# Projecting the last token group's value sums, beta and query sums as one narrow product and spreading the rows by DMA, with new queue orders

**Profile.** One profiled execution on the slowest core, in us unless ns is written; L12 is line 12 of the kernel. 1 busy time (PEld: TensorE's weight loads), 2 busy tenths in 40 slices (PEclk: granted clock), 3 DMA queues, 4 the chain that ended last, 5 costly groups with the idle time before them and its releaser, 6 DMA issues.

```text
span 83.0 us, 1825 instructions; the slowest of 8 cores (81.7 to 83.0 us)
## 1 busy us (share of the span) xinstructions
PE 77.3 (93%) x584; PEld 71.9 (87%) x584; DVE 54.6 (66%) x263; ACT 40.1 (48%) x93; POOL 27.1 (33%) x47
## 2 busy tenths in 40 slices
PE   4996999989998999899999999999999999999960
PEld 4995989747985898799999999999999999999950
DVE  0155798896099547999536165889695777657580
ACT  4303474796886999587897979910200000000000
POOL 5030122839986599990483004000000000000000
PEclk9999999999999999999999999999999999999999
DMA  0978997000000000000000000000020000200003
GB/s 14 155 139 227 381 375 292 16 0 0 0 0 0 0 12 0 0 4 0 0 0 0 0 12 0 0 0 0 0 71 0 0 0 0 95 0 12 0 1 94
DMA packets 2026, 3.94 MB, mean 47 GB/s; under 512 B 352, under 2 KB 1504, under 8 KB 1760
## 3 DMA queue, kind: packets, MB, share of 16 engines
q1 hardware_dynamic: 1872, 3.81, 15.8%
q10 hardware_dynamic: 144, 0.01, 0.1%
HBM read 3.29 MB, written 0.52 MB: 46 GB/s over the span
## 4 chain that ended last, share of the span: by engine, by line
PE 67%; DVE 11%; ACT 8%; DMA 7%; issue 3%; SPq 1%; DVEq 0%
PE down_ps L1263 32%; DMA attn_in<-in_attn 7%; PE up_ps L1250 7%; PE up_ps L1247 7%; PE up_ps L1248 6%; PE up_ps L1243 2%; PE ps L1096 2%; PE up_ps L1100 2%; DVE x_tm L844 2%; PE ps L1230 2%; DVE h_lo L715 2%; DVE x_tm L707 2%; ACT n_tm L482 2%; DVE bn_all L636 1%; ACT hidden_cm L541 1%
## 5 line engine op out<-in xcount | busy, mean ns | idle before, releaser
L1263 PEld LDWEIGHTS down_ps<-w_gated,hidden_cm 128*128 128x128 f32 x248 | 28.4, 192 | 0.3
L1263 PE MATMUL down_ps<-w_gated,hidden_cm 128*128 128x128 f32 x248 | 28.5, 275 | 0.0
L541 ACT ACTIVATE hidden_cm<-up_ps 128x384 f32<-128x384 f32 (+1 forms) x48 | 20.4, 455 | 8.7 <-PE up_ps L1250 7.2
L844 DVE SCALAR_TENSOR_TENSOR x_tm<-down_ps,comb_tm,x_tm 128x128 f32<-128x128 f32 x62 | 18.2, 345 | 6.9 <-PE down_ps L1263 6.8
L1247 PE MATMUL up_ps<-h_hi,w_hi 128*128 128x384 f32 (+1 forms) x40 | 14.6, 365 | 0.0
L1250 PE MATMUL up_ps<-h_lo,w_hi 128*128 128x384 f32 (+1 forms) x40 | 13.1, 328 | 0.3 <-DVE h_lo L715 0.3
L1248 PE MATMUL up_ps<-h_hi,w_lo 128*128 128x384 f32 (+1 forms) x40 | 13.0, 325 | 0.0
L383 POOL TENSOR_TENSOR r<-mv,minus_half 128x3 f32<-128x3 f32 (+1 forms) x6 | 4.8, 805 | 11.3 <-DVE mv L645 11.3
L1106 PE MATMUL down_ps<-warm 128*128 128x128 bf16 x80 | 7.2, 260 | 1.0 <-DVE warm L928 1.0
L1250 PEld LDWEIGHTS up_ps<-h_lo,w_hi 128*128 128x128 f32 x40 | 7.5, 188 | 0.6 <-DVE h_lo L715 0.6
L1247 PEld LDWEIGHTS up_ps<-h_hi,w_hi 128*128 128x128 f32 x40 | 7.5, 188 | 0.6 <-ACT hidden_cm L541 0.2
(11 more groups left out here) (138 smaller groups left out, 101.5 us busy)
## 6 DMA issues: line engine op xcount, KB each, us to landing
w<-in_w1T SPq DMA_DIRECT2D x1, 1024.0 KB, 9.0
w<-in_w2T SPq DMA_DIRECT2D x1, 1024.0 KB, 12.0
x_tm<-in_x SPq DMA_DIRECT2D x2, 192.0 KB, 6.4
attn_in<-in_attn SPq DMA_DIRECT2D x1, 264.0 KB, 5.9
wmod_sb<-in_wmod SPq DMA_DIRECT2D x1, 256.0 KB, 6.5
out<-x_tm SPq DMA_DIRECT2D x1, 192.0 KB, 1.9
out<-x_tm SPq DMA_DIRECT2D x3, 64.0 KB, 1.7
x_tm<-in_x SPq DMA_DIRECT2D x1, 128.0 KB, 3.1
```

Of the source, the lines that this page charges most:

```text
L541: nc.scalar.activation(hidden_of(g, e)[:, f], src, ACT.Gelu).then_inc(gelu_done, 1)
L844: ins = nc.vector.scalar_tensor_tensor(out=x2_tm[:, at], in0=down_bank(g, e, t), scalar=comb_tm[:, g.first_tile + t, e:e + 1], in1=x2_tm[: ...
L1263: ins = nc.tensor.matmul(down_bank(g, e, t), hidden_of(g, e)[:, f, tile(t)], w2_gated[:, e, f, :], start=f == 0, stop=f == 1)
```

**Starting point.**

| what | us |
|---|---|
| time, median of 3 (84.64 to 84.77) | 84.67 |
| the profiled execution: its own time | 84.8 |
| its span on the slowest core, core 5 (cores 81.7 to 83.0) | 83.0 |
| TensorE (PE) busy in the span | 77.3 (93%) |
| VectorE (DVE) busy | 54.6 (66%) |
| ScalarE (ACT) busy | 40.1 (48%) |
| share of the chain that ended last: PE 67%, DVE 11%, ACT 8%, DMA 7% | |
| group C on ACT: vsum_cm, beta_tanh, beta_cm, 128x384 each | 0.58, 0.58, 0.60 |
| group C on DVE: kv_cm, scan, o_cm | 0.62, 1.02, 0.62 |

**Computes.**

```python
vsum = v.sum(-1)                                  # one number per token and head
def step(h, inp):
    q_t, k_t, vsum_t, beta_t = inp                # beta: one number per token and head
    h = h * beta_t[..., None, None]
    h = h + (k_t * vsum_t[..., None])[:, :, None, :]
    o_t = jnp.einsum('bhj,bhjk->bhk', q_t, h)     # all rows of h are equal: only sum(q_t) counts
...
beta = sigmoid(x @ Wbeta + b_beta)
y = x + o @ Wo + b_o                              # then layernorm, gate ga, residual
...
hid = gelu(einsum('nc,efc->enf', rn, w1))         # 8 experts, 256 hidden channels each
y = einsum('enf,ecf->enc', hid, w2)
out = einsum('enc,ne->nc', y, comb)               # comb: softmax weights of the top 2
```

**Modification.** For group C the three repeated products become one product with 80 weight columns: 16 value sums at partition 0, 16 query sums at 32, 16 beta weights at 64. ScalarE brings the rows to SBUF, and three DMAs inside SBUF copy each row to the 8 partitions of its head. Two one-column products work out their bias ahead of time (`bias_narrow`). Keys are projected as before, into another bank. The order of all four engine queues is new, and the numbers of `keep_warm` products differ (80 before, 79 after). Semaphore declarations, GpSimd's queue and the rear parts of the long queue lists are left out here.

```diff
@@ -87,7 +87,7 @@
             return up_ps[:, 2] if g is A else ps0
 
         def k_bank(g):
-            return down_ps[:, 1] if g is A else ps1
+            return (down_ps[:, 1], ps1, ps0)[g.k]
 
         def q_bank(g):
             return up_ps[:, 0] if g is A else ps0
@@ -114,7 +114,13 @@
 
         BETA, V, Q = range(3)
         made_w = sb("made_w", [P, 3, P])
-        head_sums = sb("head_sums", [P, 2, HEADS])
+        ROWS = 32
+        of_heads = {"v": slice(0, HEADS), "q": slice(ROWS, ROWS + HEADS), "beta": slice(2 * ROWS, 2 * ROWS + HEADS)}
+        VQ, NARROW = slice(0, ROWS + HEADS), slice(0, 2 * ROWS + HEADS)
+        narrow_w = sb("narrow_w", [P, 2 * ROWS + HEADS])
+        first_of_head = sb("first_of_head", [P, 2 * ROWS + HEADS])
+        minus_b_beta = sb("minus_b_beta", [P, 1])
+        narrow_bias = sb("narrow_bias", [P, 1])
         OF_K, OF_V, OF_Q = range(3)
         minus_bias_part = sb("minus_bias_part", [P, 3])
         half_b_beta = sb("half_b_beta", [P, 1])
@@ -149,6 +155,8 @@
         h_cm = sb("h_cm", [P, SEQ])
         beta_tanh = sb("beta_tanh", [P, SEQ])
         beta_cm = sb("beta_cm", [P, SEQ])
+        narrow_cm = sb("narrow_cm", [P, C.n])
+        q_cm = sb("q_cm", [P, C.n])
         vsum_cm = sb("vsum_cm", [P, SEQ])
         kv_cm = sb("kv_cm", [P, SEQ])
         state_cm = sb("state_cm", [P, SEQ])
...
@@ -336,6 +355,15 @@
             sp.dma_start(w1[:], w1T).then_inc(w1_loaded, 16)
             sp.dma_start(w2[:], w2T).then_inc(w2_loaded, 16)
 
+            def spread_heads(which, ready, dst):
+                sp.wait_ge(ready, 1)
+                src = narrow_cm[of_heads[which], :].rearrange("h (o n) -> h o n", o=1)
+                sp.dma_start(dst, src.broadcast_to([HEADS, HEAD, C.n])).then_inc(spread[which], 16)
+
+            spread_heads("v", vq_done, vsum_cm[:, C.tok])
+            spread_heads("beta", narrow_beta_done, beta_cm[:, C.tok])
+            spread_heads("q", vq_done, q_cm[:])
+
             def store(g):
                 sp.wait_ge(added, nth(g, E, E))
                 sp.dma_start(out[:, g.tok], x2_tm[:, g.tok]).then_inc(stored, 16)
@@ -367,6 +395,12 @@
                            allow_small_or_imprecise_dtypes=True).then_inc(consts, 1)
             nc.gpsimd.memset(mean_w[:], 1.0 / P).then_inc(consts, 1)
             nc.gpsimd.memset(routed[:, :, MEAN:], 1.0 / P).then_inc(consts, 1)
+            nc.gpsimd.memset(narrow_w[:], 0.0).then_inc(narrow_zero, 1)
+            nc.gpsimd.memset(first_of_head[:], 0.0).then_inc(narrow_zero, 1)
+            pool.wait_ge(narrow_zero, 2)
+            nc.gpsimd.affine_select(out=first_of_head[:, of_heads["beta"]], in_=first_of_head[:, of_heads["beta"]],
+                                    compare_op=ALU.not_equal, fill=1.0, base=0, pattern=[[-HEAD, HEADS]],
+                                    channel_multiplier=1).then_inc(first_set, 1)
             pool.wait_ge(consts, 5)
 
             def rstd(ln, g):
...
@@ -507,6 +541,23 @@
                 nc.scalar.activation(beta_cm[:, g.tok], beta_tanh[:, g.tok], ACT.Identity, scale=0.5, bias=half[:])\
                     .then_inc(beta_done, 1)
 
+            def narrow_vq():
+                act.wait_ge(narrow_ps_done, 1)
+                act.wait_ge(narrow_bias_done, 1)
+                nc.scalar.activation(narrow_cm[VQ, :], ps1[VQ, 0:C.n], ACT.Identity, bias=narrow_bias[VQ])\
+                    .then_inc(vq_done, 1)
+
+            def narrow_beta_root():
+                act.wait_ge(narrow_ps_done, 1)
+                act.wait_ge(narrow_bias_done, 1)
+                nc.scalar.activation(beta_tanh[of_heads["beta"], C.tok], ps1[of_heads["beta"], 0:C.n], ACT.Tanh,
+                                     scale=0.5, bias=narrow_bias[of_heads["beta"]]).then_inc(narrow_tanh_done, 1)
+
+            def narrow_beta():
+                act.wait_ge(narrow_tanh_done, 1)
+                nc.scalar.activation(narrow_cm[of_heads["beta"], :], beta_tanh[of_heads["beta"], C.tok],
+                                     ACT.Identity, scale=0.5, bias=half[of_heads["beta"]]).then_inc(narrow_beta_done, 1)
+
             def modulate_h2(g):
 
                 act.wait_ge(n2_turned, nth(g))
@@ -547,48 +598,48 @@
             vsum(A)
             beta(A)
             normalize("1", B)
+            copy_rows()
             modulate_h(B)
-            copy_rows()
             beta_root(B)
             vsum(B)
             beta(B)
+            round_w1(0)
+            round_w1(1)
+            modulate_h2(A)
+            round_h2(A)
+            gelu(A, 0, 0)
             normalize("1", C)
-            round_w1(0)
-            modulate_h2(A)
-            round_w1(1)
-            gelu(A, 0, 0)
+            gelu(A, 0, 1)
             center_h2(A)
-            gelu(A, 0, 1)
-            round_h2(A)
             gelu(A, 1, 0)
             gelu(A, 1, 1)
             gelu(A, 2, 0)
+            gelu(A, 2, 1)
             modulate_h(C)
+            gelu(A, 3, 0)
             round_w1(2)
-            gelu(A, 2, 1)
-            gelu(A, 3, 0)
-            vsum(C)
             gelu(A, 3, 1)
             gelu(A, 4, 0)
-            beta_root(C)
+            narrow_beta_root()
+            narrow_vq()
+            narrow_beta()
+            normalize("2", B)
             gelu(A, 4, 1)
             gelu(A, 5, 0)
             gelu(A, 5, 1)
...
...
@@ -665,14 +716,20 @@
             def key_value(g):
 
                 dve.wait_ge(k_ps_done, nth(g))
-                dve.wait_ge(vsum_done, nth(g))
+                if g is C:
+                    dve.wait_ge(spread["v"], 16)
+                else:
+                    dve.wait_ge(vsum_done, nth(g))
                 dve.wait_ge(bias_part_done, 2)
                 nc.vector.scalar_tensor_tensor(out=kv_cm[:, g.tok], in0=k_bank(g)[:, 0:g.n],
                                                scalar=minus_bias_part[:, OF_K:OF_K + 1], in1=vsum_cm[:, g.tok],
                                                op0=ALU.add, op1=ALU.mult).then_inc(kv_done, 1)
 
             def scan(g):
-                dve.wait_ge(beta_done, nth(g))
+                if g is C:
+                    dve.wait_ge(spread["beta"], 16)
+                else:
+                    dve.wait_ge(beta_done, nth(g))
                 dve.wait_ge(kv_done, nth(g))
                 if g.k:
                     dve.wait_ge(scan_done, g.k)
@@ -682,11 +739,16 @@
 
             def read_state(g):
                 dve.wait_ge(scan_done, nth(g))
-                dve.wait_ge(q_ps_done, nth(g))
-                dve.wait_ge(bias_part_done, 3)
-                nc.vector.scalar_tensor_tensor(out=o_cm[:, g.tok], in0=q_bank(g)[:, 0:g.n],
-                                               scalar=minus_bias_part[:, OF_Q:OF_Q + 1], in1=state_cm[:, g.tok],
-                                               op0=ALU.add, op1=ALU.mult).then_inc(o_done, 1)
+                if g is C:
+                    dve.wait_ge(spread["q"], 16)
+                    ins = nc.vector.tensor_tensor(o_cm[:, g.tok], q_cm[:], state_cm[:, g.tok], ALU.mult)
+                else:
+                    dve.wait_ge(q_ps_done, nth(g))
+                    dve.wait_ge(bias_part_done, 3)
+                    ins = nc.vector.scalar_tensor_tensor(out=o_cm[:, g.tok], in0=q_bank(g)[:, 0:g.n],
+                                                         scalar=minus_bias_part[:, OF_Q:OF_Q + 1], in1=state_cm[:, g.tok],
+                                                         op0=ALU.add, op1=ALU.mult)
+                ins.then_inc(o_done, 1)
 
             def center_z(g):
 
@@ -866,12 +928,30 @@
 
             def sum_heads(n):
                 dve.wait_ge(attn_loaded, 16)
-                nc.vector.tensor_reduce(head_sums[:, n, :], by_head((wv, wq)[n]), AX_X, ALU.add)\
+                dve.wait_ge(narrow_zero, 1)
+                nc.vector.tensor_reduce(narrow_w[:, of_heads["vq"[n]]], by_head((wv, wq)[n]), AX_X, ALU.add)\
                     .then_inc(head_sums_done, 1)
 
             def repeat_heads(n):
                 dve.wait_ge(head_sums_done, n + 1)
-                nc.vector.tensor_copy(by_head(made_w[:, (V, Q)[n]]), repeated(head_sums[:, n, :])).then_inc(made_w_done, 1)
+                nc.vector.tensor_copy(by_head(made_w[:, (V, Q)[n]]), repeated(narrow_w[:, of_heads["vq"[n]]]))\
+                    .then_inc(made_w_done, 1)
+
+            def narrow_beta_w():
+                dve.wait_ge(attn_loaded, 16)
+                dve.wait_ge(narrow_zero, 1)
+                nc.vector.tensor_copy(narrow_w[:, of_heads["beta"]], wbeta).then_inc(narrow_w_done, 1)
+
+            def negate_b_beta():
+                dve.wait_ge(small_loaded, 16)
+                nc.vector.tensor_scalar(minus_b_beta[:], col("b_beta"), -1.0, None, ALU.mult)\
+                    .then_inc(minus_b_beta_done, 1)
+
+            def shift_narrow():
+                dve.wait_ge(narrow_bias_ps_done, 1)
+                nc.vector.tensor_scalar(narrow_bias[VQ], ps1[VQ, 2:3], -1.0, None, ALU.mult)
```

(206 more changed lines are left out.)

61 lines of the change are left out of this document (18 added, 43 removed).

**Effect.** New time over old: 1.026, so slower.

| | us |
|---|---|
| time after, median of 4 (86.30 to 87.35) | 87.05 |
| before, median of 4 beside it (84.64 to 84.87) | 84.72 |
| ratio, 95% interval | 1.026 (1.019 to 1.033) |
| span of the slowest core: before, after | 83.0, 85.2 |
| median span of the cores: before, after | 82.7, 84.3 |

The change makes the kernel 2.3 us slower. The median core loses 1.65 us and the slowest 2.2 us: the slowest core now ends 0.9 us behind the median one, where before it was 0.35 us, so part of the loss lies on single cores (spans before 81.7 to 83.0, after 83.8 to 85.2).

What follows compares the result with a forecast made beforehand. TensorE was taken to bound the kernel: 0.70 us from products and 0.6 to 0.9 from switches, less about 0.2 for bias products and 0.1 to 0.3 on VectorE, net 1.0 to 1.4 less: 83.6 us, range 82.9 to 84.6.

Steps and rivals of the forecast that it cites:

- the sum of 1.0 to 1.4 us: Whole kernel: net time saved after TensorE savings of 0.70 and 0.6 to 0.9 us, less added bias products and VectorE pieces.
- A product fewer is TensorE time at the end: TensorE queue, group C: two fewer products give 0.70 us, fewer switches 0.6 to 0.9, coming off the kernel's end.
- shorter waits of 0.22 and 0.33 us: TensorE near group B: both waits may shrink, as the second residual comes earlier and B's products follow a reordered ScalarE.
- Each spread takes 2 us, the last rows land at 30.7: Group C's DMAs inside SBUF: 2 us each, partly overlapping; values near 29.7, beta and query sums by 30.7 us.
- The output product stands 2 us later, so the detour is hidden: Group C on TensorE: output product ready near 32 to 32.5 us, now about 2 us later behind four `up` products of B.
- A stall of up to 0.5 us behind ScalarE's burst of activations: ScalarE runs three activations and B's normalization back to back while TensorE wants the gelus: stall up to 0.5 us likely.
- 0.1 to 0.3 us in the head, ahead of the first expert product: Small VectorE pieces added near the first scan: 0.1 to 0.3 us of extra time.
- The way to a slower kernel: Spreads run one after another at over 3 us each, or ScalarE delays B's transposes; TensorE waits 2 us or more: 85.5 us.

**Why the prediction was wrong.**

The forecast was 83.6 us, faster with a chance of 0.80; measured were 87.05 us against 84.72. The step that failed is the sum of 1.0 to 1.4 us: it counted the two products spared on TensorE in full at the end of the kernel, and it had no term for what the new orders cost. The products' time did not come through, and the orders cost 1.15 us.

The largest part of the loss, about half, is the price of the new queue orders in the four queues. With the new orders and the three old products, so without narrow product and transfers, the kernel took 85.95 us, 1.014 times the kernel before (84.82 beside it): 1.15 us. The other half is two things. With the narrow product, but with transfers that copy a constant and land long before anybody wants them, it took 86.43 us: the one product in place of three cost 0.5 us more, where it should have given time back. With the real transfers it took 87.05 us: their landing cost 0.6 us, on the slowest core only, as the median core's end did not move (75.89 and 75.91 us after the first attention product).

The traces show two places where the orders lose. The first expert product starts 0.5 us later (11.52 against 11.02 us after the first attention product; 0.15 of it comes from the added preparation). And VectorE does B's router steps between the read of group C's state and C's statistics. When TensorE has finished C's output product, VectorE is still in them for 0.85 us, and TensorE later waits 1.0 us for C's normalized rows on most cores (0.5 us with the three products). With transfers landed early, putting C's multiply, scan and read ahead of these steps cut that wait to 0.3 us and took the end 0.85 us forward, on the four cores at full granted clock.

Point by point:

- *A product fewer is TensorE time at the end: 1.0 to 1.4 us off.* This step failed. Three products did become one, and TensorE's busy time fell from 77.3 to 76.8 us. But with early transfers B's expert products start at 24.76 us with the narrow product and at 24.68 with three products: the 0.37 us less of work ahead of them went to two waits. The narrow product waits 0.42 us, as its bank is busy until B's residual is done, and the transposes of B wait 0.28 us behind its three activations. In the old orders, with transfers landed early, the narrow product made the kernel 1.2 us slower than before (85.80 us, 1.013). The terms given add up to 0.8 to 1.3 us; the rest of the 1.0 to 1.4 was to come from shorter waits of 0.22 and 0.33 us. The second did go, but the first became 0.42 and the one of 0.28 was new.
- *Each spread takes 2 us, the last rows land at 30.7.* This term was mis-sized: the three took 3.7, 4.8 and 5.9 us on the slowest core, the last landing at 35.7. The Trainium skill, "DMA: Bandwidth & Descriptors", section "Anatomy of one DMA", gives a fit, made for transfers issued by GpSimd, of 2.0 us plus the bytes at 436 GB/s; an estimate from it is 2.5 us for 192 KB. The trace does not agree (3.7 us for the first of the three), and the measurement decides. With the narrow product and real transfers in the old orders the kernel took 90.38 us, 5.7 us more than before, of which early landing brought 4.6 back: TensorE waited 2.3 to 4.0 us for group C, and on the slowest core the granted clock was 0.50 for some 6 us, from the end of the wait on.
- *The output product stands 2 us later, so the detour is hidden.* It came out on the median core, but by luck: from the narrow product to the last rows the detour took 9.3 us on the slowest core where 4.7 were forecast, and it fitted only because the output product came 4.3 us later (27.80 against 23.49 us after the first attention product) and not 2. On the median core its input was done 0.1 us before TensorE came to it. With the new orders early landing gave 0.6 us on the slowest core and nothing on the median one. But the room was bought by placing C's work later on VectorE, which then had 13.1 of 14 us to do between 33 and 47 us, against 9.5 before. That price was not in the sum.
- *A stall of up to 0.5 us behind ScalarE's burst of activations.* Right in size: 0.28 us at the transposes of B; a wait of 0.33 us at B's first expert products went.
- *0.1 to 0.3 us in the head, ahead of the first expert product.* It was 0.5. With the old orders and the same extra steps it was 0.15, in the range, so 0.35 is the order. By the timeline `modulation_rows` stands ahead of `z_from_o(A)` and waits 0.43 us for VectorE; that this is the reason was not tried alone.
- *The way to a slower kernel: spreads over 3 us each, TensorE waiting 2 us or more, 85.5 us.* The first half came true. The waits were there in part (1.31 and 0.56 us on the slowest core), but the larger one remained at 1.0 us with early transfers, so it was not the landing.

So the 2.3 us of the metric are about 1.15 for the orders with the added preparation (0.5 of it in the head), 0.5 for the narrow product and its activations, and 0.6 for the cores where the transfers land latest. How the rest of the orders' 1.15 us and the narrow product's 0.5 us lie step by step was not isolated: the 0.85 us on VectorE was measured with the narrow product and holds part of both. Nor was the swap of the state's read tried with real transfers. On the slowest core it could bring little, since the query sums land at 35.7 us and the state is read at 35.83; on the others it stays open.

The Trainium skill, "PSUM — Partial Sum Buffer", section "Engine vs sequencer instructions", calls VectorE's queue strict first in, first out. The trace agrees: with C's multiply and scan moved ahead and the transfers landed early, the scan was done at 31.4 us and the state was read at 35.81, right after a copy that had waited 1.77 us for another engine.

**What to carry to other kernels.**

In this kernel work taken from the busiest engine did not count, as what feeds its next products did not come earlier too: check the banks and the activations around the removed products before adding up their time. An order that hides a long transfer moves other work back; price it by the room of the engine that then has to do that work. When a wait seems to be for a transfer, test it with a transfer that lands early, and look at what stands in front of the waiting step in its own queue.

**What the runs showed of the hardware.**

- Transfers inside SBUF of 192 KB in rows of 1,536 B landed in 3.7 to 4.3 us for the first, and 4.6 to 5.9 for the third over the cores of the change; 64 KB in rows of 512 B landed in 2.4 to 3.8 us over all three and all cores.
- A small VectorE step varied by a factor of eight: the 128x3 `minus_square` took 0.96 us at 36.73, while GpSimd added a 128x384 tile (36.35 to 37.65), against 0.12 us before with GpSimd idle. With C's read moved ahead it took 0.33 us, with GpSimd busy on another tile. That GpSimd is the reason is not shown.
- A wait of TensorE cost more than itself on some cores. With group C's steps put first on VectorE, TensorE waited 2.1 us on every core, on core 3 up to 47.9 us. On core 3 the views by stretches show (the third number from the end is the granted clock, 1.00 being the 2.4 GHz level and 0.50 the 1.2 GHz one):

```profile
44.00:48.00 4.00, 1.93 (x14) 1.64 (x13) 3.75 (x21) 2.96 (x7) 1.17 (x2) 0.98 0.01 2
48.00:51.50 3.50, 3.50 (x15) 3.50 (x16) 0.97 (x3) 0.49 (x1) 0.00 (x0) 0.54 0.02 5
51.50:56.00 4.50, 4.50 (x29) 4.50 (x28) 1.12 (x8) 3.70 (x9) 0.00 (x0) 1.00 0.00 0
```

Four of the eight cores fell so, the others kept 1.00 through the same wait. In the change, whose longest wait there is 1.3 us, no core's mean over the span is below 0.995 in any of its four executions.
